# First unit's normalisations on GpSimd instead of VectorE, with new instruction lists

## What was changed

In the first unit LNX and HNX are taken from VectorE's list and put on GpSimd's. The arithmetic is the same. VectorE's LNS and HNS get a wait so that the moments of two jobs ago aren't overwritten before GpSimd has read them. In the table, LNX, HNX, FIN and S of the first unit have new durations, three margins are changed, and all offsets (LATER) are new, so the lists of all engines differ in all units.

```diff
 STAGES_OF_UNIT = {
+    ("FIN", 0): [("dve", 1.18, 1.27)],
+    ("HNX", 0): [("pool", 0.95, 1.02)],
...
+    ("LNX", 0): [("pool", 0.95, 1.02)],
...
+    ("S", 0): [("pe", 0.22, 0.4), ("dve", 0.65, 0.74)],
...
-NEAR_US = {"wire": 0.04, "sp": 0.35, "pe": 0, "dve": 0.15, "act": 0, "pool": 0.1}
+NEAR_US = {"wire": 0.3, "sp": 0.2, "pe": 0, "dve": 0.15, "act": 0.05, "pool": 0.05}
 LATER = {
-    "LOADX": ((-20.6,), (-1.4,), (16.4,), (-20.7,)),
+    "LOADX": ((-38.9,), (12.8,), (14.7,), (-21.7,)),
...
-    "M": ((-17, -10.4), (-11.3, -11.9), (-17.8, -57.1), (-23.1, -54.7)),
+    "M": ((14.4, -4.1), (9.1, 3.6), (-20.8, -41.9), (1.6, -62.3)),
...
-HNX_AT = counted(of_kind("dve", "HNX"))
+HNX_AT = counted(of_kind("pool", "HNX") + of_kind("dve", "HNX"))
...
-XN_AT = counted(of_kind("dve", "LNX"))
+XN_AT = counted(of_kind("pool", "LNX") + of_kind("dve", "LNX"))
...
+                    elif name == "LNX":
+                        pool.wait_ge(rooted, LNP_AT[("LNP", u, b, 0)] + 1)
+                        if j >= 2:
+                            wait_turned(pool, ("XT", *JOBS[j - 2], 0))
+                        for t in range(NT):
+                            last = pool.tensor_scalar(xn[j % 2][:, t, :], xs[x_at][:, t, :], mv[j % 2][:, t, 0:1], rstd[j % 2][:, t:t + 1], ALU.subtract, ALU.mult)
+                            if t < NT - 1:
+                                s.done(last)
+                        last.then_inc(xn_ready, 1)
+                    elif name == "HNX":
+                        o_at = uses_before("o", (u, b))[1]
+                        pool.wait_ge(h_rooted, HNP_AT[("HNP", u, b, 0)] + 1)
+                        for t in range(NT):
+                            last = pool.tensor_scalar(o[o_at][:, t, :], xs[x_at][:, t, :], hmv[b % 2][:, t, 0:1], hrstd[b % 2][:, t:t + 1], ALU.subtract, ALU.mult)
+                            if t < NT - 1:
+                                s.done(last)
+                        last.then_inc(h_normed, 1)
...
+                        if u == 0 and j >= 2:
+                            dve.wait_ge(xn_ready, XN_AT[("LNX", *JOBS[j - 2], 0)] + 1)
...
-                        if u < 3 and j >= 2:
+                        if u == 2:
                             wait_turned(dve, ("XT", *JOBS[j - 2], 0))
...
+                        if u == 0 and b >= 2:
+                            dve.wait_ge(h_normed, HNX_AT[("HNX", u, b - 2, 0)] + 1)
```

More of the change, by code:

```diff
@@ new lines @@
+    "LOADX": ((-38.9,), (12.8,), (14.7,), (-21.7,)),
+    "LOADC": ((-0.7,), (0,), (-23.7,), (0,)),
+    "VC": ((23.9,), (0,), (-20.1,), (0,)),
+    "LNS": ((62.2,), (0,), (73.7,), (61,)),
+    "LNP": ((-71.1,), (0,), (9,), (4,)),
+    "LNX": ((-14.6,), (0,), (5.8,), (8.1,)),
+    "XT": ((55.5,), (58.2,), (50,), (34.1,)),
+    "KT": ((68.7,), (0,), (0,), (0,)),
+    "KSPLIT": ((13.8,), (71.4,), (29.4,), (-0.5,)),
+    "STACKK": ((-75.7,), (8.3,), (-106.2,), (-49.3,)),
+    "QSPLIT": ((29.5,), (-46.4,), (63.9,), (59.7,)),
@@ new lines @@
+    "STACKQ": ((-49.1,), (-53.8,), (-23.7,), (-63,)),
+    "ROWSK": ((-9.7, -2.8), (13.6, 4.9), (25.8, 61.2), (-44.3, -26.4)),
+    "ROWSQ": ((-43.6,), (-38.7,), (-13.8,), (-85.3,)),
[6 rows of a table added]
+    "FIN": ((47.7,), (44.6,), (0,), (0,)),
+    "HNS": ((-44.1,), (0,), (0,), (-79.5,)),
+    "HNP": ((-131.7,), (0,), (0,), (-102.1,)),
+    "HNX": ((-7.5,), (0,), (0,), (-13.9,)),
+    "STOREN": ((-41.9,), (0,), (0,), (0,)),
+    "HT": ((-7.3,), (0,), (0,), (38.4,)),
+    "HG": ((21.9,), (0,), (0,), (-1.5,)),
+    "STOREX": ((8.1,), (-18.7,), (-32.7,), (-60.3,)),
@@ new lines @@
+    "LOADN": ((0,), (-52.1,), (0,), (0,)),
+    "K": ((0,), (-62.9,), (62.8,), (24.5,)),
+    "Q": ((0,), (-3.5,), (21.3,), (16.4,)),
+    "V": ((0,), (-14.8,), (-2.8,), (32.8,)),
+    "LOADY": ((0,), (0,), (41.6,), (0,)),
+    "MOE": ((0,), (0,), (-11.8,), (0,)),
+    "ROWSC": ((0, 0), (0, 0), (-40, -40), (0, 0)),
+    "BPROJ": ((0,), (0,), (16.9,), (0,)),
+    "OTT": ((0,), (0,), (-55.6,), (-9.3,)),
+    "PROJ": ((0,), (0,), (9.9,), (29.6,)),
+    "XB": ((0,), (0,), (-38.6,), (0,)),
+    "STOREB": ((0,), (0,), (8.9,), (0,)),
@@ L220 @@
+    "HNG": ((0,), (0,), (0,), (-103.4,)),
+    "RC": ((0,), (34.3,), (0,), (0,)),
+    "RX": ((0,), (81.1,), (0,), (0,)),
+    "RANK": ((0,), (10.6,), (0,), (0,)),
+    "RH": ((0,), (28.5,), (0,), (0,)),
+    "TH": ((0,), (-2.3,), (0,), (0,)),
+    "NAME": ((0,), (-27,), (0,), (0,)),
+    "LOADB": ((0,), (-25.8,), (0,), (0,)),
+    "XR": ((0,), (-30,), (0,), (0,)),
+    "XTT": ((0,), (-6.7,), (0,), (0,)),
+    "XE": ((0,), (-69.9,), (0,), (0,)),
+    "XS": ((0,), (60.4,), (0,), (0,)),
 }
@@ L1590, in _ @@
                         for t in range(NT):
[L1591 to L1597, removed]
+                            if t == 0 and b == 0:
+                                dve.wait_ge(norm_loaded, 80)
+                            last = dve.scalar_tensor_tensor(out=o[o_at][:, t, :], in0=o[o_at][:, t, :], scalar=hmv[b % 2][:, t, 0:1], in1=g1, op0=ALU.subtract, op1=ALU.mult)
                             if t < NT - 1:
```

## The computation

```python
def _layernorm(x, axis=-1, eps=1e-05):
    m = jnp.mean(x, axis=axis, keepdims=True)
    v = jnp.var(x, axis=axis, keepdims=True)
    return (x - m) / jnp.sqrt(v + eps)
...
x = x + tanh(g_xattn[0]) * attention(ctx_2048, _layernorm(x), b, itok)      # unit 0
x = x + tanh(g_ffn[0]) * _L0_ffn_ref(_layernorm(x), ...)                    # unit 1: attention + 8 experts, 2 per row
x = x + tanh(g_xattn[1]) * _L1_xattn_ref(_layernorm(x), ctx_2048, ...)      # unit 2: attention over 512 keys
x = x + tanh(g_ffn[1]) * _L1_ffn_ref(_layernorm(x), ...)                    # unit 3: causal attention; then experts
```

## The kernel as it stood

| | us |
|---|---|
| median of 3 runs | 2340.32 |
| profiled execution, its own time | 2337.12 |
| span of the profiled execution | 2335.3 |
| TensorE (PE) busy | 2089.0 (89%) |
| VectorE (DVE) busy | 1589.4 (68%) |
| ScalarE (ACT) busy | 1380.5 (59%) |
| GpSimd (POOL) busy | 1307.1 (56%) |
| mean granted TensorE clock | 0.967 |

### One profiled run, no edit

The page is one execution under the profiler, slowest core; times in us unless marked ns, Lnnn a source line. Parts: engine busy times, 40 slices in busy tenths (PEclk is TensorE's granted clock), DMA queues, the critical chain, the costliest instruction groups (busy, mean ns, idle before and its releaser), DMA issues. The chain is left out here.

```text
span 2335.3 us, 53307 instructions
## 1 busy us (share of the span) xinstructions
PE 2089.0 (89%) x17443; PEld 1534.9 (66%) x17444; DVE 1589.4 (68%) x4078; ACT 1380.5 (59%) x2463; POOL 1307.1 (56%) x2161
## 2 busy tenths in 40 slices
PE   2899998899899989999999999999827999999991
PEld 1455555666666556666666667777527999999991
DVE  4699877965554887777777768888773444444446
ACT  3689885666556767777777787777711222222223
POOL 5556525658776543333333248887534666666664
PEclk9999999999999999999999999999958999999996
DMA  6888837466656765556564446665282422222224
GB/s 186 215 205 212 205 91 200 115 172 161 175 142 157 188 165 120 150 133 156 136 152 118 121 114 151 163 163 147 72 285 58 106 38 34 38 36 36 36 36 155
DMA packets 227138, 312.04 MB, mean 134 GB/s; under 512 B 30134, under 2 KB 163192, under 8 KB 220538
## 3 DMA queue, kind: packets, MB, share of 16 engines
q1 hardware_dynamic: 197546, 260.20, 44.0%
q0 software_dynamic: 22864, 36.66, 7.6%
q10 hardware_dynamic: 6528, 12.58, 1.5%
HBM read 207.70 MB, written 102.56 MB: 133 GB/s over the span
## 5 line engine op out<-in xcount | busy, mean ns | idle before, releaser
L1632 DVE TENSOR_REDUCE mx<-s_ps 128x2 f32<-128x512 f32 (+1 forms) x1024 | 661.6, 683 | 190.0 <-PE s_ps L1184 110.3
L1307 ACT ACTIVATE ex<-t_ps 128x512 f32<-128x512 f32 (+1 forms) x1280 | 681.5, 580 | 135.7 <-PE t_ps L1213 106.9
L1213 PE MATMUL t_ps<-qs,ks 123*128 123x256 bf16 x2048 | 355.6, 276 | 8.0 <-ACT ex L1307 5.8
L1236 PE MATMUL pv_ps<-ex,va 128*17 128x256 f32 (+1 forms) x5120 | 327.1, 373 | 2.0 <-ACT ex L1307 1.7
L2132 PEld LDWEIGHTS x_up_ps<-x_rows_t,x_wnow 128*128 128x128 f32 x2272 | 266.9, 193 | 5.3 <-issue 0.9
L2132 PE MATMUL x_up_ps<-x_rows_t,x_wnow 128*128 128x128 f32 x2272 | 267.5, 276 | 1.1 <-DVE x_pre L2196 0.7
L1301 ACT ACTIVATE qs<-tr_ps 27x2048 bf16<-27x2048 bf16 x128 | 239.4, 1870 | 41.7 <-PE tr_ps L1197 38.7
L1213 PEld LDWEIGHTS t_ps<-qs,ks 123*128 123x128 bf16 x2048 | 178.2, 99 | 122.6 <-ACT ex L1307 40.9
L2142 PE MATMUL x_y_ps<-wdn,x_act 128*128 x1136 | 257.1, 379 | 1.2 <-DVE x_y L2207 1.2
L2162 ACT ACTIVATE x_rows_t<-x_rt_ps 128x256 f32<-128x256 f32 x72 | 27.6, 384 | 350.1 <-PE x_rt_ps L2121 350.1
L2142 PEld LDWEIGHTS x_y_ps<-wdn,x_act 128*128 128x128 f32 x1136 | 210.3, 190 | 27.2 <-issue 1.6
(11 more groups left out here) (308 smaller groups left out, 3970.4 us busy)
## 6 DMA issues: line engine op xcount, KB each, us to landing
q_parts<-pq SPq DMA_DIRECT2D x128, 192.0 KB
qs<-q_parts SPq DMA_DIRECT2D x64, 384.0 KB, 4.9
qs<-q_parts SPq DMA_DIRECT2D x192, 128.0 KB, 5.8
k_parts<-pk SPq DMA_DIRECT2D x96, 192.0 KB
ks<-k_parts SPq DMA_DIRECT2D x96, 192.0 KB
ks<-k_parts SPq DMA_DIRECT2D x288, 64.0 KB
ks<-ctx_k_parts SPq DMA_DIRECT2D x64, 192.0 KB
ks<-ctx_k_parts SPq DMA_DIRECT2D x192, 64.0 KB
```

Source lines behind the costliest of these rows:

```text
L1213: last = pe.matmul(dst[:, t * T:(t + 1) * T], key[0:ROWS, h, t * P:(t + 1) * P], qs[q_at][0:ROWS, h, :], start=True, stop=True)
L1236: last = pe.matmul(pv_ps[i * VS:i * VS + VW, q0:T], val[:, t, k * QH + i, :], e, start=r == 0 and t == 0, stop=r == srcs - 1 and t == NT - ...
L1307: act.activation(ex[:, n % EXPS, 0:w], t_ps[n % 2][:, 0:w], ACT.Exp).then_inc(t_read, 1)
L1632: dve.tensor_reduce(dst, s_ps[n % S_BANKS][:, :].rearrange("p (a b) -> p a b", a=dst.shape[-1]), AX.X, ALU.max).then_inc(s_read, 1)
```

## A guess before measuring

VectorE could bound only early in the first unit, with ScalarE next; TensorE alone is full later. About 15 us gained less 2 for GpSimd's queue took 13 off 2340: 2327 us, 8 times in 10 between 2303 and 2348.

## Measured

Slower: a run takes 1.5% more time than it did.

The kernel after takes 2376.29 us, median of 8 runs (2368.6 to 2383.11); before, run beside it, 2341.46 us (8 runs, 2331.45 to 2345.11). The ratio is 1.0153, 95% interval 1.0131 to 1.0174: slower by about 36 us by the ratio (34.8 by the medians). The profiled execution has a span of 2367.7 us, 32.4 more than before.

A forecast was written before the change was run, and what follows sets the result against it.

The forecast's parts named there:

- VectorE's relief: First unit: 64 instructions leave VectorE, 30.7 us busy; a little under half, about 15 us, was to come back.
- Cost on GpSimd: First unit: each normalisation was to take GpSimd 0.35 to 0.6 us, 22 to 38 us in all.
- the small steps of the row maxima: First unit, on GpSimd: a normalisation can hold up these parts by about 1 us; 2 us in all for GpSimd's queue.
- Free room on GpSimd: First unit, 175 to 292 us: GpSimd has 43 of 117 us free to take the normalisations.
- The lists: All four units dealt anew: outside the first unit some 10 us either way, put at zero.
- The other side: Gaps where TensorE is full, or score maxima's parts held up on GpSimd: 2354 us; slower by over 0.5%: chance 0.20.

## Looking back

### Why the prediction was wrong

The main cause is the length of the step on GpSimd. A normalisation of 128x256 numbers takes GpSimd 1.22 us, where VectorE took 0.50 to 0.54 us, and the rows that come out are needed by TensorE at a fixed place in its list. With only those 64 instructions handed back to VectorE, and every list otherwise the new one, the kernel took 2348.5 us instead of 2376.3. With the steps left on GpSimd but cut to 96 columns, 0.69 us each, it took the same 2348.5 us. So all 28 us of the move go with the length; the crossings, the extra waits and GpSimd's order cost nothing that this shows. TensorE's waits for the two norms in the first 520 us account for 22 of the 28: 6.8 us with the steps handed back, 28.7 after the change. The other 7 us or so are the new lists: with the steps on VectorE in both, 2348.5 us against 2343.9 for the kernel before, run beside it, ratio 1.0031 (1.0015 to 1.0047).

Two steps of the forecast failed. The move was to cost next to nothing: 0.35 to 0.6 us for each step in GpSimd's free time, and 2 us in all for its queue. A step takes 1.22 us, and the move cost 28 us. And VectorE's relief was to bring 15 us; it brought nothing that can be seen. The second would have been enough to miss: with 0.69 us for each step, near the upper end of 0.6 that the forecast gave it, the kernel still took 2348.5 us and not 2327.

Point by point:

- *Cost on GpSimd.* The forecast put one normalisation at 0.35 to 0.6 us, 22 to 38 us in all, from half of a copy of twice the size and from the duration in the change's own table. It measured 1.22 us, 78 us in all. A copy was no neighbour for this two-operation instruction: with constants for mean and root it still took 1.08 us, so the per-row operands are not the bulk. The table was no measurement either: it had 0.64 us for a pair on VectorE, where the pairs took 0.9 to 1.0 us. The Trainium skill's page "GPSIMD Engine Reference", section "Performance versus the Vector engine", has GpSimd at about half of VectorE's speed on a two-input addition; here, with one tensor input, it is 2.3 to 2.4 times as long as in the trace before. The same page, under "When to use GPSIMD", calls one-input work roughly line-rate; the traces here don't bear that out for this instruction, and the measurement decides.
- *What it holds up.* The forecast feared for the small steps of the row maxima, at about 1 us. They weren't it: TensorE's own wait for the maxima's parts from 117 to 350 us was 0.6 us, 0.3 us with the steps handed back. It was the consumer of the norm itself. TensorE works its list in order, and the transposition of the normalised rows has score and value matmuls behind it; the lists were dealt with 0.95 us for a pair of normalisations, and the pair takes 2.45. TensorE stood still for the second norm 14 times, 15.8 us in all (1.9 us before), and for the first 6 times, 12.9 us in all (7.8 before). The second norm is the dearer one: with the first alone back on VectorE the kernel took 2369.3 us, and 21 of the 28 us stayed.
- *Free room on GpSimd.* That the engine had 43 of 117 us free was true (with 74 us of work it wasn't close to the other three, as the forecast had it), and it was no protection. With 96 columns GpSimd was still 75% busy from 117 to 292 us, and the move cost nothing. With the second norm alone on it, at full width, it was 68% busy, and the kernel was 21 us slower. It is the delay of one step, not the load, that counts here.
- *VectorE's relief.* The forecast took half of the 30.7 us back, as VectorE was 91% busy and TensorE waited for its row maxima. It is worth nothing that these runs show: with 0.69 us on GpSimd, VectorE had 149 us of work from 117 to 292 us, and 158 with the steps on VectorE; both kernels took 2348.5 us. TensorE's wait for the maxima was 5.7 and 6.9 us in the two, and 6.2 before. VectorE used the free time to wait for scores, 25.0 us instead of 19.1 between 117 and 350 us. ScalarE was 89 to 90% busy in both, and TensorE 91 to 92%. A small gain may be hidden: TensorE's waits for the norms were still 10.9 us at 0.69 us a step, against 6.8 with the steps on VectorE.
- *The lists.* Put at zero with some 10 us either way, they cost about 7 us by themselves. They come from four changed margins (wire, sp, act and pool), not three, besides the durations and offsets. They also make the move cheaper: with the old lists and the steps on GpSimd the kernel took 2389.6 us, 47 us above before. So counted the other way the move costs 47 us and the new lists win 13 back; the split of 28 and 7 holds for the new lists alone.
- *The other side.* The way to slower that was named had two halves. Gaps in the units where TensorE is full didn't come: 395.56 us busy of the 400 from 1000 us on, 395.61 before. A hold-up behind normalisations on GpSimd did, but of the norm's own rows and not of the score maxima's parts. The loss lay in the first unit, 27 us by 350 us.
- *The clock.* In the profiled execution after the change TensorE's granted clock was 0.87 over the first 117 us, 0.99 before. This doesn't carry the loss: with constants in the normalisations it was 0.99 there, and that execution took 2373.3 us, the one after the change 2369.8.

What stays open is how the lists' 7 us are made up. The first score matmul starts at 72.7 us with the new lists and the norms on VectorE, at 61.3 us before, and TensorE is 8 us behind by 117 us, which fits, but the one attempt to bring it forward, on the kernel after the change, delayed other loads and left the time at 2377.6 us. It is also not shown what lists dealt with the measured 2.45 us for a pair would give; they might hide part of the length.

### What to carry to other kernels

Before a step is moved to another engine, find the duration of that very form there (operations, inputs, size), not that of a copy; where the trace has none, measure it. In fixed lists a step that comes later than its place holds up all that stands behind its consumer, here 28 us for 64 steps that were each 0.7 us longer than on VectorE. Whether lists dealt with the right duration would have hidden this is not shown here. An engine that is 90% busy needn't be what the others wait for: its relief is worth the waits that it ends, and when three engines are near 90% that may be nothing. To tell a move from the lists dealt with it, hold the lists and move only the steps.

### What the runs showed of the hardware

- GpSimd's tensor_scalar with two operations in f32: 1.22 us at 256 columns, 0.69 us at 96, from which I estimate 3.3 ns for a column and 0.37 us fixed. Constants in place of the per-partition operands save 0.14 us. VectorE's time for the same 128x256 form wasn't fixed: 0.50 to 0.54 us in the first 520 us before, 0.41 to 0.46 us with the new lists and the steps on VectorE.
- VectorE's own steps got longer with the normalisations on GpSimd: the scaled addition of 128x512 numbers, two inputs in SBUF, took 1040 ns on average from 117 to 350 us with the new lists and the steps on VectorE, and 1151 ns after the change. In the kernel before it took 944 ns, with as much work on GpSimd as in the first of these (118 and 116 us), so the order of the steps counts too. By the Trainium skill's page "GPSIMD Engine Reference", section "Specifications", the two engines share SBUF interfaces and contend where a VectorE instruction has two SBUF inputs; these traces agree, with 0.1 us for each of 12 such steps from the move and 0.1 us from the lists. The row maxima, which VectorE takes from PSUM, stayed at 681 to 682 ns. Before:

```profile
L1661 DVE SCALAR_TENSOR_TENSOR xs<-o,tanh_g,xs 128x512 f32<-128x512 f32 x13 | 12.3, 944 | 0.0
```

New lists, normalisations on VectorE:

```profile
L1676 DVE SCALAR_TENSOR_TENSOR xs<-o,tanh_g,xs 128x512 f32<-128x512 f32 x13 | 13.5, 1040 | 0.0
```

After:

```profile
L1682 DVE SCALAR_TENSOR_TENSOR xs<-o,tanh_g,xs 128x512 f32<-128x512 f32 x12 | 13.8, 1151 | 0.0
```

- The granted clock after the change was 0.70 from 60 to 70 us and 0.50, which is 1.2 GHz, from 70 to 90 us. It fell in a gap of 16.8 us without a matmul, from 61.5 to 78.3 us, which came 4 us behind another of 18.6 us. With constants in the normalisations the gaps at the same places were 15.8 and 18.1 us, and the mean clock of the first 117 us was 0.99, against 0.87 after. So such gaps don't always bring the low level.
